# A state-space stage of an eight-core kernel: read-out, softplus and gate rearranged between the engines

## The chip, the cores and the metric

The kernel is one program on the 8 cores of one Trainium2 chip. Each core computes 2 of the 16 sequences, with no exchange between cores. A core has TensorE (PE), VectorE (DVE), ScalarE (ACT), GpSimd (POOL) and a sync engine that issues transfers (SP); each runs its own queue of instructions in order, and waits on semaphores. The metric is the device time of the slowest core in microseconds (us), as a median of several executions: 505.36 us before the change, from three runs between 505.16 and 506.06.

## The reference

The program is a stack of four attention-like layers and four feed-forward layers, each followed by a layernorm. The change touches one of them, the state-space layer (`_L2_attn_ref`), with 256 inner channels, 16 states, 2 sequences of 256 steps on a core:

```python
xz = jnp.einsum('bld,ed->bel', hidden_states, in_proj_w)
x, z = (xz[:, :D_INNER, :], xz[:, D_INNER:, :])
x_pad = jnp.pad(x, ((0, 0), (0, 0), (D_CONV - 1, 0)))
xc = sum((conv_w[None, :, k, None] * x_pad[:, :, k:k + L] for k in range(D_CONV)))
x = silu(xc + conv_b[None, :, None])
x_dbl = jnp.einsum('bld,ed->ble', xt, x_proj_w)          # dt_lo, Bm, Cm
delta = jax.nn.softplus(jnp.einsum('blr,dr->bld', dt_lo, dt_proj_w) + dt_proj_b)
A = -jnp.exp(A_log.astype(jnp.float32))
def step(h, inp):
    d_t, B_t, C_t, x_t = inp
    dA = jnp.exp(d_t[..., None] * A)
    h = dA * h + (d_t * x_t)[..., None] * B_t[:, None, :]
    y = jnp.einsum('bdn,bn->bd', h, C_t)
    return (h, y)
y = jnp.swapaxes(ys, 0, 1) + D * xt
y = y * silu(jnp.swapaxes(z, 1, 2))
return jnp.einsum('bld,md->blm', y, out_proj_w)
```

## The kernel before

The program runs eight stages one after the other, each in a block of its own; in the profiled execution the state-space stage (`selective_scan`) lies between 287 and 376 us. The 256 inner channels are NCH = 2 chunks k of 128 partitions; the 512 tokens of a core (2 sequences of T = 256) lie along the free axis, so a tile is 128x512. Names of this stage carry the prefix `m_` in the profile.

The order on every engine is that of the code, written by hand:

- **Projections.** PE computes x (banks 4 and 7) and z (banks 5 and 6) as four groups of three products (helper lines L62 to L64). For each chunk DVE makes the four taps of the convolution (L1938 the first, L1941 three more), ACT applies silu to z (`sz`, L1839) and to x (`xt`, L1842), PE projects both chunks of `xt` to dt, B and C (L1887), ACT copies dt (L1844) and B and C (L1845, L1846) out of the bank, DVE keeps the low part of B and C (L1947), PE projects dt back to 256 channels (L1891, into banks 4 and 7).
- **The next stage's setup.** `ahead` lets each engine do its part of the setup of the next layer at a fixed place. SP loads two expert matrices of 512 KB and the router's weights. On DVE, between the convolution and L1947, stand two casts of those matrices (L769) and one of the router's weights, 128x8 (L771); POOL then subtracts (L777, L783).
- **Softplus.** With a = abs(v), softplus(v) is relu(v) + log(1 + exp(-a)), with a correction of the rounding of 1 + exp(-a). ACT makes abs (L1852), exp (L1855), relu (L1857) and log (L1860). DVE makes `one` = (en + 1) - 1 (L1951), relu + en (L1954), minus `one` (L1958), plus log = `delta` (L1962), and `dx` = delta x xt (L1965). The exponentials of a_log are made on ACT in two parts (L1847, L1862) and negated by DVE (L1971). Two memsets write zeros at the first step of each sequence into the two banks in which the decays will stand (L1969).
- **Scan.** 16 states x 2 chunks are NQ = 32 steps q. PE broadcasts row n of B and of C over the partitions (L1900, L1903), ACT makes the decay exp(delta x A) (L1870) and copies C (L1876), DVE makes the input dx x B (`dbu`, L1980) and the scan (L1990, `h`), POOL makes the read-out h x C (`hc`, L1832), PE adds it up over n in bank 5 or 6, one for each chunk, with a product by the identity (L1914).
- **Gate and output.** When all 32 sums are there (`sum_done`), DVE makes for each sequence s the two products and sums D x xt + y (L1995), and one product by `sz` over both chunks (L1998). PE adds the residual (helper line L88), projects the gated rows out (L1922), and the layernorm's tail follows: statistics (L288, L294, L297), a power on POOL (L109), the normalisation (L98), turns on PE (L118) and the two parts for the next stage (L113, L104).

`keep_running(bank, n)` issues n products of a constant tile (L277) whose results nobody reads. Such products stand in the tail of this stage before and after.

## Time and profile before

| | us |
|---|---|
| median of three runs | 505.36 |
| the profiled execution | 505.77 |
| its span on the slowest core, core 1 | 504.0 |
| spans of the other cores | 499.9 to 503.4 |
| span of core 4, to which one row below belongs | 501.8 |
| core 1: PE busy | 439.1 |
| core 1: DVE busy | 394.2 |
| core 1: ACT busy | 240.4 |
| core 1: POOL busy | 212.1 |

The profile is one execution, recorded on every core; rows are of core 1 unless they say otherwise. The span runs from the first to the last instruction; 1.8 us of the execution's time lie around it. A busy engine is not a bound: each stage has its own, and the rows below are of the state-space stage. A matrix product in fp32 appears as two PE records, and is one PE product in the code.

### The profile page before, as it was taken

Reading aid. Unit: us, or ns where it says so; the run is one execution under the profiler, and the core shown is the slowest. Engines: PE = TensorE matmul, PEld = TensorE weight load, DVE = VectorE, ACT = ScalarE, POOL = GpSimd, SP = SyncE. Lnnn points to the kernel's source line nnn. Section 1 sums busy time; section 2 is a strip of 40 time slices with the busy share of each in tenths; the row PEclk is TensorE's granted clock in tenths of the full one; section 3 lists DMA queues with packets and bytes.
Section 4 is the critical chain, followed back from the end, with each engine's and each line's share of the span. In section 5 each row is a group of like instructions: output and inputs, shape, how many; then the busy total and the mean of one; then the engine's idle time right before and its main releaser. Section 6 shows DMA issues by size and latency. Waiting matters only on the chain. (4 is left out here: it accounts for less than half of the span.)

```text
span 504.0 us, 6955 instructions; the slowest of 8 cores (499.9 to 504.0 us)
## 1 busy us (share of the span) xinstructions
PE 439.1 (87%) x2355; PEld 321.2 (64%) x2355; DVE 394.2 (78%) x778; ACT 240.4 (48%) x423; POOL 212.1 (42%) x198
## 2 busy tenths in 40 slices
PE   7979889879999998889999963988788999987883
PEld 5757657758888898767777721322256777756572
DVE  5897577677988864488888669999959888767893
ACT  2340955035355525177776257555407776250420
POOL 2783234244454432423553342777711565313221
PEclk9798989998999999999999975799999999997995
DMA  6730300400000000216220130000003220000000
GB/s 163 205 124 1 85 0 1 167 12 1 0 1 3 1 1 22 85 30 149 86 83 2 42 105 0 0 1 1 1 17 110 84 69 0 1 1 1 1 2 21
DMA packets 10876, 21.16 MB, mean 42 GB/s; under 512 B 3060, under 2 KB 5720, under 8 KB 10776
## 3 DMA queue, kind: packets, MB, share of 16 engines
q1 hardware_dynamic: 10376, 18.72, 12.1%
q0 software_dynamic: 320, 1.84, 1.6%
q8 instruction: 19, 0.31, 0.3%
q14 instruction: 17, 0.14, 0.1%
q10 hardware_dynamic: 144, 0.15, 0.1%
HBM read 20.44 MB, written 0.26 MB: 41 GB/s over the span
## 5 line engine op out<-in xcount | busy, mean ns | idle before, releaser
L1180 DVE TENSOR_TENSOR f_hl<-bank,f_hh 128x512 fp32r<-128x512 f32 x92 | 63.1, 689 | 4.1 <-ACT f_hh L918 1.7
L861 POOL TENSOR_TENSOR f_w_l<-f_w_in,f_w_h 128x1024 fp32r<-128x1024 f32 (+1 forms) x19 | 41.0, 2161 | 45.7 <-ACT f_w_h L887 45.7
L277 PE MATMUL bank<-still 128*128 128x256 bf16 x415 | 53.5, 286 | 2.3 <-PEq L251 1.2
L1171 DVE CAST f_hh<-bank 128x512 fp32r<-128x512 f32 x66 | 45.5, 690 | 11.4 <-ACT bank L909 6.6
L1832 POOL TENSOR_TENSOR m_hc<-m_h,m_cs 128x512 f32<-128x512 f32 x32 | 40.6, 1270 | 25.2 <-DVE m_h L1990 25.2
L277 PEld LDWEIGHTS bank<-still 128*128 128x128 bf16 x415 | 41.9, 103 | 10.4 <-issue 2.6
L874 POOL TENSOR_TENSOR f_acc<-f_acc,f_tmp 128x512 f32<-128x512 f32 x20 | 25.8, 1291 | 53.3 <-DVE f_tmp L1132 53.3
L1914 PE MATMUL bank<-m_hc,idF 128*128 128x512 f32 x64 | 38.5, 698 | 8.6 <-POOL m_hc L1832 8.5
L62 PE MATMUL bank<-f_hh,f_w_h 128*128 128x512 f32 x92 | 40.9, 445 | 4.3 <-DVE f_hl L1180 4.3
L1372 POOL TENSOR_TENSOR a_up_in<-a_up_in 128x256 f32<-128x256 f32 x32 | 24.0, 761 | 48.0 <-DVE a_up_in L1667 47.8
L909 ACT ACTIVATE bank<-bank 128x512 f32<-128x512 f32 x52 | 30.1, 584 | 24.2 <-PE bank L958 24.2
L1990 DVE TENSOR_TENSOR_SCAN m_h<-bank,m_dbu 128x512 f32<-128x512 f32 x32 | 38.9, 1217 | 0.0
L64 PE MATMUL bank<-f_hl,f_w_h 128*128 128x512 f32 x92 | 36.6, 398 | 0.0
L63 PE MATMUL bank<-f_hh,f_w_l 128*128 128x512 f32 x92 | 36.3, 395 | 0.0
L1870 ACT ACTIVATE bank<-m_delta,m_a 128x510 f32<-128x510 f32 x32 | 22.1, 690 | 24.0 <-DVE m_h L1990 23.7
L909 ACT ACTIVATE bank<-bank,f_b 128x512 f32<-128x512 f32 x40 | 26.2, 659 | 15.0 <-PE bank L958 14.2
L1554 PE MATMUL bank<-a_va,a_pt 128*128 128x65 f32 x256 | 30.9, 275 | 0.0
L1554 PEld LDWEIGHTS bank<-a_va,a_pt 128*128 128x128 f32 x256 | 29.8, 192 | 0.9
L1404 ACT ACTIVATE a_pt<-bank 128x512 f32<-128x512 f32 x32 | 18.7, 594 | 24.4 <-PE bank L1539 24.4
L1914 PEld LDWEIGHTS bank<-m_hc,idF 128*128 128x128 f32 x64 | 10.7, 204 | 29.1 <-POOL m_hc L1832 26.0
L1678 DVE TENSOR_REDUCE a_negm<-bank 128x2 f32<-128x512 f32 x32 | 22.1, 689 | 6.5 <-PE bank L1513 5.9
L62 PEld LDWEIGHTS bank<-f_hh,f_w_h 128*128 128x128 f32 x92 | 17.3, 188 | 14.8 <-DVE f_hl L1180 6.8
(389 smaller groups left out, 1133.5 us busy)
## 6 DMA issues: line engine op xcount, KB each, us to landing
f_w_in<-in_f_w SPq DMA_DIRECT2D x19, 512.0 KB, 3.6
a_up_in<-in_a_up SPq DMA_DIRECT2D x5, 512.0 KB, 8.7
f_w_in<-in_f_w SPq DMA_DIRECT2D x8, 256.0 KB, 4.7
m_sel<-in_m_sel POOLq DMA_DIRECT2D x1, 1024.0 KB, 8.8
f_sel<-in_f_sel POOLq DMA_DIRECT2D x3, 256.0 KB, 7.9
a_fw_in<-in_f_w SPq DMA_DIRECT2D x1, 576.0 KB, 3.8
a_cs<-in_a_cs SPq DMA_DIRECT2D x2, 256.0 KB, 7.9
a_wout<-in_a_wout SPq DMA_DIRECT2D x1, 512.0 KB, 11.5
```

Of the source, the lines that this page charges most:

```text
L62: nc.tensor.matmul(out, wh, xh, start=start, stop=False)
L63: nc.tensor.matmul(out, wl, xh, start=False, stop=False)
L64: return nc.tensor.matmul(out, wh, xl, start=False, stop=stop)
L277: self.nc.tensor.matmul(bank[:, 0:T], self.still[:, 0:P], self.still[:], start=True, stop=True)
L861: pool.tensor_tensor(w_l[:, e % WR, :], w_in[:, e % RAW, :], w_h[:, e % WR, :].bitcast(F32), ALU.subtract).then_inc(w_low, 1)
L909: act.activation(hidden, hidden, act_fn, bias=b1[:, k:k + 1] if biases else 0.0).then_inc(h_act, 1)
L1171: v.tensor_copy(hh[:, k % HR, :], hidden).then_inc(h_high, 1)
L1180: v.tensor_tensor(hl[:, k % HR, :], hidden, hh[:, k % HR, :].bitcast(F32), ALU.subtract).then_inc(h_split, 1)
L1554: m = nc.tensor.matmul(out, pt[:, n % NP, k * T + t * P:k * T + (t + 1) * P], va[:, k, h, :], start=(k == 0), stop=(k == KC - 1))
L1832: pool.tensor_tensor(hc[:, q % RC, :], h[:, q % RH, :], cs[:, n % 2, :], ALU.mult).then_inc(hc_done, 1)
L1914: nc.tensor.matmul(ps[bY[k]][:], self.idF[:], hc[:, q % RC, :], start=(n == 0), stop=(n == NST - 1)).then_inc(sum_done, 1)
L1990: v.tensor_tensor_scan(h[:, q % RH, :], dA[q % RA], dbu[:, q % RD, :], 0.0, ALU.mult, ALU.add).then_inc(h_done, 1)
```

## The change

- D x xt is no longer made by DVE at the end: ACT builds a diagonal matrix of D for each chunk (`diag`), and PE multiplies `xt` by it as the first product of the sum over the states.
- The first tap of the second chunk's convolution is made by ACT (`first_tap`), at the head of its queue.
- The exponentials of a_log are one instruction, ahead of the copies of dt, B and C. In place of the second part a one-column exponential stands (`loads_exp`).
- relu is made by DVE, out of the bank, and the order of the softplus sum is another. The zeros and the negation stand earlier.
- The last read-out product (q = 31) is made by DVE instead of POOL.
- The gate is one product out of the bank for each chunk and sequence, and the output projection goes chunk by chunk.
- 12, 12 and 6 constant products (`keep_running`) stand ahead of the two x projections and of the dt projection.

```diff
             def gpsimd(pool, ahead):
-                for q in range(NQ):
+                for q in range(NQ - 1):
...
             def scalar(act, ahead):
+                act.wait_ge(xz_ps, NCH)
+                act.activation(cv[:, 1, :], ps[bX[1]][:], ACT.Copy, scale=cw[:, 1, KCONV - 1:KCONV]).then_inc(first_tap, 1)
...
+                for k in range(NCH):
+                    act.activation(diag[:, k, :], self.idF[:], ACT.Copy, scale=cvec[:, k, 2:3]).then_inc(diag_done, 1)
...
+                act.activation(am[:], a_log[:], ACT.Exp).then_inc(a_exp, 1)
                 act.wait_ge(dbl_ps, 1)
...
-                act.activation(am[:, 0, :], a_log[:, 0, :], ACT.Exp)
...
-                for k in range(NCH):
-                    act.activation(rl[:, k, :], ps[bDP[k]][:], ACT.Relu, bias=cvec[:, k, 1:2]).then_inc(rl_done, 1)
...
-                act.activation(am[:, 1, :], a_log[:, 1, :], ACT.Exp).then_inc(a_exp, 1)
+                act.activation(loads_exp[:], cvec[:, 0, 0:1], ACT.Exp)
...
             def tensor(pe, ahead):
                 for k in range(NCH):
+                    self.keep_running(ps[bC[1]], 12)
                     pe.wait_ge(xt_done, k + 1)
...
+                self.keep_running(ps[bC[1]], 6)
                 pe.wait_ge(dt_kept, 1)
...
+                pe.wait_ge(diag_done, NCH)
+                for k in range(NCH):
+                    nc.tensor.matmul(ps[bY[k]][:], diag[:, k, :], xt[:, k, :], start=True, stop=False)
...
-                    pe.wait_ge(hc_done, q + 1)
-                    nc.tensor.matmul(ps[bY[k]][:], self.idF[:], hc[:, q % RC, :], start=(n == 0),
+                    if q < NQ - 1:
+                        pe.wait_ge(hc_done, q + 1)
+                    else:
+                        pe.wait_ge(last_read, 1)
+                    nc.tensor.matmul(ps[bY[k]][:], self.idF[:], hc[:, q % RC, :], start=False,
...
-                for s in range(S):
-                    pe.wait_ge(y_done, s + 1)
-                    for t in range(KC):
-                        for k in range(NCH):
+                for k in range(NCH):
+                    for s in range(S):
+                        pe.wait_ge(y_done, k * S + s + 1)
+                        for t in range(KC):
...
             def vector(dve, ahead):
-                    link(v.tensor_scalar(dst, src, cw[:, k, KCONV - 1:KCONV], None, ALU.mult))
+                    if k == 0:
+                        link(v.tensor_scalar(dst, src, cw[:, k, KCONV - 1:KCONV], None, ALU.mult))
+                    else:
+                        dve.wait_ge(first_tap, 1)
...
+                dve.wait_ge(a_exp, 1)
+                v.tensor_scalar(am[:], am[:], -1.0, None, ALU.mult).then_inc(a_neg, 1)
+                for k in range(NCH):
+                    dve.wait_ge(ab_done, k + 1)
+                    v.tensor_scalar(rl[:, k, :], ps[bDP[k]][:], cvec[:, k, 1:2], 0.0, ALU.add, ALU.max).then_inc(rl_done, 1)
...
-                    v.tensor_tensor(rl[:, k, :], rl[:, k, :], en[:, k, :], ALU.add).then_inc(sp_step, 1)
...
-                    v.tensor_tensor(rl[:, k, :], rl[:, k, :], one[:, k, :], ALU.subtract).then_inc(sp_step, 1)
+                    v.memset(dA[k][:, 0:NB:T], 0.0)
+                    v.tensor_tensor(rl[:, k, :], rl[:, k, :], one[:, k, :], ALU.add).then_inc(sp_step, 1)
...
-                dve.wait_ge(sum_done, NQ)
-                for s in range(S):
-                    cols = slice(s * T, (s + 1) * T)
-                    for k in range(NCH):
-                        m = v.scalar_tensor_tensor(y[:, k, cols], xt[:, k, cols], cvec[:, k, 2:3], ps[bY[k]][:, cols],
-                                                   ALU.mult, ALU.add)
-                    link(m)
-                    v.tensor_tensor(y[:, :, cols], y[:, :, cols], sz[:, :, cols], ALU.mult).then_inc(y_done, 1)
+                dve.wait_ge(c_kept, NST)
+                dve.wait_ge(sum_done, NQ - RC)
+                dve.wait_ge(h_done, NQ)
+                v.tensor_tensor(hc[:, (NQ - 1) % RC, :], h[:, (NQ - 1) % RH, :], cs[:, (NST - 1) % 2, :],
+                                ALU.mult).then_inc(last_read, 1)
+                for k in range(NCH):
+                    dve.wait_ge(sum_done, NQ - NCH + k + 1)
+                    for s in range(S):
+                        cols = slice(s * T, (s + 1) * T)
+                        v.tensor_tensor(y[:, k, cols], ps[bY[k]][:, cols], sz[:, k, cols], ALU.mult).then_inc(y_done, 1)
```

Where instructions stand now. First PE's queue between the last group of the z projection (L64) and the first broadcasts of B and C (L1900 and L1903 before, L1905 and L1908 after):

```order
-L1887 MATMUL bank<-m_xt,m_xp_w 128x512 x2
-L1891 MATMUL bank<-m_dbl,m_dt_w 128x512 x2
...
+L277 MATMUL bank<-still 128x256 x12
+L1891 MATMUL bank<-m_xt,m_xp_w 128x512
+L277 MATMUL bank<-still 128x256 x12
+L1891 MATMUL bank<-m_xt,m_xp_w 128x512
+L277 MATMUL bank<-still 128x256 x6
+L1896 MATMUL bank<-m_dbl,m_dt_w 128x512 x2
```

Constant products stand before each projection; the second dozen stands between the two x projections.

ACT's queue from the start of the stage, before:

```order
L1839 ACT_TABLE_LOAD
L1839 ACTIVATE m_sz<-bank 128x512 x2
L1842 ACTIVATE m_xt<-m_cv,m_cvec 128x512 x2
L1844 ACTIVATE m_dbl<-bank 32x512
L1845 ACTIVATE m_bc<-bank 32x512
L1846 ACTIVATE m_bc_hi<-bank 32x512
L1847 ACT_TABLE_LOAD
L1847 ACTIVATE m_a<-m_a_log 128x16
```

and after:

```order
L1840 ACTIVATE m_cv<-bank,m_cw 128x512
L1843 ACT_TABLE_LOAD
L1843 ACTIVATE m_sz<-bank 128x512 x2
L1845 ACTIVATE m_diag<-idF,m_cvec 128x128 x2
L1848 ACTIVATE m_xt<-m_cv,m_cvec 128x512 x2
L1849 ACT_TABLE_LOAD
L1849 ACTIVATE m_a<-m_a_log 128x32
L1851 ACTIVATE m_dbl<-bank 32x512
L1852 ACTIVATE m_bc<-bank 32x512
L1853 ACTIVATE m_bc_hi<-bank 32x512
```

The tap stands ahead of the first table load, the diagonals ahead of `xt`, and the second table load ahead of the copies of dt, B and C.

DVE's queue from the low part of B and C to the inputs of the scan, before:

```order
L1947 TENSOR_TENSOR m_bc<-bank,m_bc_hi 32x512
L1951 TENSOR_SCALAR m_one<-m_en 128x512 x2
L1954 TENSOR_TENSOR m_relu<-m_relu,m_en 128x512 x2
L1958 TENSOR_TENSOR m_relu<-m_relu,m_one 128x512 x2
L1962 TENSOR_TENSOR m_delta<-m_relu,m_log 128x512 x2
L1965 TENSOR_TENSOR m_dx<-m_delta,m_xt 128x512
L1969 MEMSET bank 128x2 x2
L1971 TENSOR_SCALAR m_a<-m_a 128x32
L1965 TENSOR_TENSOR m_dx<-m_delta,m_xt 128x512
L1980 TENSOR_TENSOR m_dbu<-m_dx,bank 128x512 x2
```

and after:

```order
L1965 TENSOR_SCALAR m_a<-m_a 128x32
L1968 TENSOR_SCALAR m_relu<-bank,m_cvec 128x512 x2
L1971 TENSOR_SCALAR m_one<-m_en 128x512
L1973 TENSOR_TENSOR m_one<-m_en,m_one 128x512
L1971 TENSOR_SCALAR m_one<-m_en 128x512
L1973 TENSOR_TENSOR m_one<-m_en,m_one 128x512
L1977 MEMSET bank 128x2
L1978 TENSOR_TENSOR m_relu<-m_relu,m_one 128x512
L1977 MEMSET bank 128x2
L1978 TENSOR_TENSOR m_relu<-m_relu,m_one 128x512
L1982 TENSOR_TENSOR m_delta<-m_relu,m_log 128x512
L1984 TENSOR_TENSOR m_dx<-m_delta,m_xt 128x512
```

The two relus joined DVE's queue; the negation left its place between the two `dx`, and each `delta` is now followed by its own `dx`.

## Rows read from the trace of the kernel before

**Rows 1.** Windows, core 1: us, busy us (instructions) per engine, PE clock, DMA

```profile
287.00:310.50 23.50, 12.02 (x24) 5.28 (x24) 17.28 (x27) 16.46 (x24) 6.10 (x6) 0.67 0.26 78
310.50:365.00 54.50, 45.90 (x88) 14.87 (x88) 53.83 (x63) 28.49 (x46) 39.34 (x31) 0.89 0.00 1
```

**Rows 2.** Timeline, PE's projections: start, us, engine, line, operation, count [idle before <-releaser]

```profile
289.79 0.40 PE L64 MATMUL bank<-XL,m_wh 128*128 128x512 f32 x1
...
292.03 1.12 PE L1887 MATMUL bank<-m_xt,m_xp_w 128*128 128x512 f32 x2 [1.84 <-ACT m_xt L1842]
...
295.04 2.07 PE L1887 MATMUL bank<-m_xt,m_xp_w 128*128 128x512 f32 x2 [1.88 <-ACT m_xt L1842]
...
297.79 3.78 PE L1891 MATMUL bank<-m_dbl,m_dt_w 32*128 32x512 f32 x4 [0.68 <-ACT m_dbl L1844]
...
371.64 1.47 PE L277 MATMUL bank<-still 128*128 128x256 bf16 x12
```

**Rows 3.** Windows of one us: PE's granted clock is the third number from the end

```profile
295.00:296.00 1.00, 0.96 (x1) 0.50 (x2) 1.00 (x2) 0.00 (x0) 1.00 (x1) 0.50 0.00 0
...
322.00:323.00 1.00, 1.00 (x3) 0.55 (x4) 0.51 (x2) 0.96 (x2) 0.91 (x1) 0.89 0.00 0
```

**Rows 4.** Timeline, ACT's instructions from the start of the stage to relu

```profile
287.11 1.28 ACT L1839 ACT_TABLE_LOAD   x1 [0.72 <-PEq L251]
...
289.52 1.30 ACT L1839 ACTIVATE m_sz<-bank 128x512 f32<-128x512 f32 x2 [1.13 <-PE bank L64]
...
294.26 0.72 ACT L1842 ACTIVATE m_xt<-m_cv,m_cvec 128x512 f32<-128x512 f32 x1 [2.28 <-DVE m_cv L1941]
...
297.14 0.59 ACT L1844 ACTIVATE m_dbl<-bank 32x512 f32<-32x512 f32 x1 [2.16 <-PE bank L1887]
...
301.60 0.69 ACT L1852 ACTIVATE m_abs<-bank,m_cvec 128x512 f32<-128x512 f32 x1 [0.43 <-PE bank L1891]
...
303.23 1.25 ACT L1857 ACTIVATE m_relu<-bank,m_cvec 128x512 f32<-128x512 f32 x2
```

**Rows 5.** Timeline, DVE's instructions from the second chunk's taps to the first scan

```profile
291.92 2.31 DVE L1941 SCALAR_TENSOR_TENSOR m_cv<-bank,m_cw,m_cv 128x510 f32<-128x510 f32 x3
...
298.98 0.68 DVE L1947 TENSOR_TENSOR m_bc<-bank,m_bc_hi 32x512 fp32r<-32x512 f32 x1 [1.32 <-ACT m_bc_hi L1846]
...
302.84 0.94 DVE L1951 TENSOR_SCALAR m_one<-m_en 128x512 f32<-128x512 f32 x2 [3.18 <-ACT m_en L1855]
...
306.45 1.29 DVE L1962 TENSOR_TENSOR m_delta<-m_relu,m_log 128x512 f32<-128x512 f32 x2
...
308.60 0.69 DVE L1965 TENSOR_TENSOR m_dx<-m_delta,m_xt 128x512 f32<-128x512 f32 x1
...
310.51 1.22 DVE L1990 TENSOR_TENSOR_SCAN m_h<-bank,m_dbu 128x512 f32<-128x512 f32 x1
```

**Rows 6.** Timeline, the cast of the router's weights and POOL's products of the setup

```profile
294.92 5.01 POOL L777 TENSOR_TENSOR f_w_l<-f_w_in,f_w_h 128x1024 fp32r<-128x1024 f32 x2 [6.03 <-DVE f_w_h L769]
...
295.35 2.31 DVE L771 CAST f_wrh<-f_wr_in 128x8 fp32r<-128x8 f32 x1
```

**Rows 7.** The same cast on core 4

```profile
298.92 1.76 DVE L771 CAST f_wrh<-f_wr_in 128x8 fp32r<-128x8 f32 x1 [0.93 <-DMA f_rank<-in_f_rank]
```

**Rows 8.** Timeline, the end of the stage on all engines

```profile
363.78 2.49 POOL L1832 TENSOR_TENSOR m_hc<-m_h,m_cs 128x512 f32<-128x512 f32 x2 [0.45 <-DVE m_h L1990]
...
365.10 2.35 PE L1914 MATMUL bank<-m_hc,idF 128*128 128x512 f32 x4 [0.58 <-POOL m_hc L1832]
...
367.49 0.87 DVE L1995 SCALAR_TENSOR_TENSOR m_gated<-m_xt,m_cvec,bank 128x256 f32<-128x256 f32 x2 [2.67 <-PE bank L1914]
...
369.14 1.16 PE L1922 MATMUL bank<-m_out_w,m_gated 128*128 128x128 f32 x8 [0.83 <-DVE m_gated L1998]
...
371.85 0.49 DVE L288 BATCH_NORM_STATS2 m_stats<-bank 128x6 f32<-128x128 f32 x2 [0.36 <-PE bank L1922]
...
372.74 0.72 DVE L98 TENSOR_SCALAR X<-bank,m_meanvar,m_rstd 128x128 f32<-128x128 f32 x2
...
373.64 0.73 DVE L98 TENSOR_SCALAR X<-bank,m_meanvar,m_rstd 128x128 f32<-128x128 f32 x2 [0.18 <-POOL m_rstd L109]
```

More of the change, by code:

```diff
@@ L1800, in main @@
             dbu, h, hc, cs = (sb(n, [P, k, NB]) for n, k in (("dbu", RD), ("h", RH), ("hc", RC), ("cs", 2)))
-            y = sb("gated", [P, NCH, NB])
+            y, diag, loads_exp = sb("gated", [P, NCH, NB]), sb("diag", [P, NCH, P]), sb("loads_exp", [P, 1])
             bX, bZ, bDBL, bDP, bB, bC, bY = (4, 7), (5, 6), 0, (4, 7), (0, 1), (2, 3), (5, 6)
@@ L1818, in main @@
             one_done, sp_step, delta_done = sem("one_plus_exp"), sem("softplus_step"), sem("softplus_done")
+            first_tap = sem("first_tap")
+            diag_done, last_read = sem("diagonal_ready"), sem("last_readout")
             y_done, chain, a_exp, a_neg = sem("gated_ready"), sem("dve_chain"), sem("a_exp"), sem("a_negated")
@@ L1924, in tensor @@
                                                  start=False, stop=(t == KC - 1 and k == NCH - 1))
-                    m.then_inc(tail[s].y_ps, 1)
+                        if k == NCH - 1:
+                            m.then_inc(tail[s].y_ps, 1)
                 self.keep_running(ps[bB[0]], 12)
@@ L1951, in vector @@
                     v.tensor_scalar(one[:, k, :], en[:, k, :], 1.0, 1.0, ALU.add, ALU.subtract).then_inc(one_done, 1)
+                    dve.wait_ge(one_done, k + 1)
+                    v.tensor_tensor(one[:, k, :], en[:, k, :], one[:, k, :], ALU.subtract).then_inc(sp_step, 1)
                 for k in range(NCH):
                     dve.wait_ge(rl_done, k + 1)
-                    v.tensor_tensor(rl[:, k, :], rl[:, k, :], en[:, k, :], ALU.add).then_inc(sp_step, 1)
-                for k in range(NCH):
-                    dve.wait_ge(one_done, k + 1)
                     dve.wait_ge(sp_step, k + 1)
-                    v.tensor_tensor(rl[:, k, :], rl[:, k, :], one[:, k, :], ALU.subtract).then_inc(sp_step, 1)
+                    v.memset(dA[k][:, 0:NB:T], 0.0)
+                    v.tensor_tensor(rl[:, k, :], rl[:, k, :], one[:, k, :], ALU.add).then_inc(sp_step, 1)
                 for k in range(NCH):
@@ L1962, in vector @@
                     v.tensor_tensor(delta[:, k, :], rl[:, k, :], lw[:, k, :], ALU.add).then_inc(delta_done, 1)
-                for k in range(NCH):
                     dve.wait_ge(delta_done, k + 1)
                     v.tensor_tensor(dx[:, k, :], delta[:, k, :], xt[:, k, :], ALU.mult).then_inc(dx_done, 1)
-                    if k == 0:
-                        dve.wait_ge(rl_done, NCH)
-                        for bank in dA:
-                            v.memset(bank[:, 0:NB:T], 0.0)
-                        dve.wait_ge(a_exp, 1)
-                        v.tensor_scalar(am[:], am[:], -1.0, None, ALU.mult).then_inc(a_neg, 1)
                 def inputs(q):
@@ L1990, in vector @@
                     v.tensor_tensor_scan(h[:, q % RH, :], dA[q % RA], dbu[:, q % RD, :], 0.0, ALU.mult, ALU.add).then_inc(h_done, 1)
-                dve.wait_ge(sum_done, NQ)
-                for s in range(S):
-                    cols = slice(s * T, (s + 1) * T)
-                    for k in range(NCH):
-                        m = v.scalar_tensor_tensor(y[:, k, cols], xt[:, k, cols], cvec[:, k, 2:3], ps[bY[k]][:, cols],
-                                                   ALU.mult, ALU.add)
-                    link(m)
-                    v.tensor_tensor(y[:, :, cols], y[:, :, cols], sz[:, :, cols], ALU.mult).then_inc(y_done, 1)
+                dve.wait_ge(c_kept, NST)
[8 more added lines that the diff above has]
+                        v.tensor_tensor(y[:, k, cols], ps[bY[k]][:, cols], sz[:, k, cols], ALU.mult).then_inc(y_done, 1)
                 for s in range(S):
```

## The prediction

> **What bounds the kernel now.** I read the windows by stage first [rows 1], then the timeline of the state-space stage engine by engine. The reader is to see that the stage has three parts with three limits. In the scan, 54.5 us long, DVE is busy for 53.83: nothing in the change alters what DVE does there per step, so that part can neither shrink nor grow by more than the 0.67 us that DVE stands. The front, 23.5 us, has no full engine (DVE 17.28, ACT 16.46, PE 12.02): it is a chain through all of them, and its end is the first scan at 310.51 [rows 5]. The end of the stage is a chain too, from the last scan to the last normalisation at 373.64 [rows 8]. So the question is when the first scan starts, and how long after the last scan the last normalisation comes.
>
> PE's granted clock matters in the front. The first x projection takes 1.12 us, the second, the same product, 2.07 [rows 2]; at 295 to 296 us the clock is 0.50 [rows 3], the 1.2 GHz level, after PE had stood idle 1.84 and 1.88 us around the one product [rows 2]. It is back at 2.4 GHz only at 322 [rows 3], in the scan. The two dt products take 3.78 us at the low level. A product at 1.2 GHz therefore occupies PE for 3.78 - 2.07 = 1.71 us before the next can follow, and at 2.4 GHz half of that, 0.86, and ends 1.12 after its start.
>
> **The front, part by part (times of core 1).**
>
> *ACT.* The table load was hidden, at 287.11, before the first product ended [rows 4]. Now the tap stands ahead of it and waits for the second projection (ready near 288.8: PE's last group ends at 290.19 [rows 2], and a group takes 0.7). A scaled copy of 128x512 out of a bank is not in the trace; the nearest rows are 0.59 (32x512 copy) and 0.65 (silu, 1.30 for two) [rows 4]; I take 0.60: to 289.4. The load, 1.28: 290.7. Two silu, 1.3: 292.0. Two diagonals of 128x128: below, half a wide copy would be 0.2 each; above, a whole one 0.6; I take 0.25, nearer the small end as the width is a quarter: 292.5. The first `xt`, 0.72: 293.2. It was there at 292.0 [rows 2], so this is 1.2 later. DVE drops one tap of about 0.75 and ends the second chunk at 293.5 instead of 294.23 [rows 5], so the second `xt` is ready at 294.2. Then the table load for exp, 1.28, and the exponential, 0.2: ACT is free at 295.7, before the copies need it.
>
> *PE.* If the clock stays at 2.4 GHz: twelve constant products take 1.47 [rows 2] and are done at 291.7, in idle time. The first x projection 293.25, occupying PE to 294.1; the second dozen, 1.3 net of the overlap, to 295.4; the second projection 295.4 to 296.5. The dozen thus delays the projection by 1.2 against `xt`, and the full clock gives back 0.95: dt, B and C are in the bank at 296.5 against 297.1, only 0.6 earlier. The dt copy, 0.59, to 297.15; six constant products lie beside it. The dt products at 2.4 GHz: done at 298.3 and 299.2, the second against 301.6 [rows 4]. This 2.4 us is the main gain, and it hangs on the clock.
>
> *DVE after that.* The low part of B and C comes after three copies at 298.4, to 299.1; the negation, 0.2, plus 0.1 (below); the first relu to 300.0; the second relu starts then. Before, ACT had both relus, 1.25, on its own way to the logarithm [rows 4], but DVE was the longer queue, and relu's 0.7 now joins it: relu 0.7; `one` and its difference for two chunks, each difference waiting for the one before, 2 x (0.46 + 0.66) = 2.25; memset and sum twice 1.5; `delta` and `dx` twice, each `dx` waiting for its own `delta`, 2.8 (0.6 to 0.7 each [rows 5]); two inputs 1.2; 8.5 in all. The first scan starts at 308.5, against 310.51: **2.0 us earlier**. The logarithm is ready near 303 and needed at 304.5, so ACT's saved relus buy nothing; the moved exponential takes 0.2 off DVE's path and no more.
>
> Bounds: a diagonal at 0.6 instead of 0.25 delays everything by 0.7 (gain 1.3); all dependent pairs without a gap and a free negation give 2.4.
>
> *A port.* The cast of 128x8 elements takes 2.31 us while POOL's two products run [rows 6]; 0.18 would fit its size, so it stands until POOL's first product ends. The negation is a small operation of the same kind. POOL starts 0.7 earlier than before, as DVE's casts do, and its 5.01 end near 299.2: the negation at 299.1 would stand 0.1, which is in the sum; were POOL as late as before, 0.8. The Trainium skill, "SBUF — State Buffer", section "Who interferes with whom", says that VectorE in a two-port mode and GpSimd exclude each other for a whole instruction. By that rule the front gains 2.0; without it 2.1. The trace agrees as far as the cast goes.
>
> **The scan.** Diagonal products, two of 1.12, run after the first broadcasts, in the several us in which PE waits for the first inputs. PE will again stand there, fall to 1.2 GHz, and catch up: 0 us, with the 0.67 us of DVE's idle time as the bound downwards.
>
> **The end.** PE was given the last read-out when POOL finished it, 363.78 + 2.49 = 366.27 [rows 8]. DVE ends its last scan at 364.8 and now makes the product itself, 0.69: 365.5. PE, started on the one before at 365.10, is free at 365.96 and ends the last sum at 367.1 instead of 367.45. The two residual products (half width each, together as one: 0.86) occupy PE to 367.8. The first chunk's gate products ran meanwhile; the second's, 0.43 each (L1995's pair is 0.87 [rows 8]), are done at 367.5 and 367.9. Before, DVE needed 4 products and 2 wide ones, 3.1 us, before and between PE's two groups. Now PE's 16 records run without a stop: 8 took 1.16 [rows 8], so about 0.125 each; the first sequence's output ends with the twelfth at 369.45, the second's at 369.95. Statistics of the first at 369.5; those of the second 0.89 later (371.85 to 372.74 [rows 8] is one such chain), 370.4, against 371.85. The last normalisation follows 1.79 after the second statistics as before: 372.2 against 373.64, **1.4 us earlier**. Bounds: 1.0 if PE's records keep the pace of a start-up (0.145), 1.5 if the statistics pack tighter. The layers after it do not change.
>
> **Sum.** 2.0 + 1.4 = 3.4. The profiled execution took 505.77, which gives 502.4; the median of the runs lies 0.41 below it: 502.0. With the bounds (2.3 to 3.9) the likeliest case's own range is 501.5 to 503.1.
>
> **The rivals.**
> 1. *The setup's transfer is late.* On core 4 the router's cast waited for its transfer until 298.92 and ended at 300.7 [rows 7]; DVE could not make the low part of B and C before, and the second relu would start at 302.3: first scan near 310.8, no gain in the front. The change moves no transfer. If the slowest core is such a one: 505.36 - 1.4 = 504.0. Against it: core 4 is 2.2 us shorter than core 1, whose cast did not wait [rows 6].
> 2. *The constant products don't hold the clock.* It is at 1.2 GHz from 295 on, as before [rows 3]. The rest of the second dozen takes twice as long, the second x projection ends at 297.7, the six products (1.3) run past the dt copy to 298.65, the dt products end at 302.4, 0.8 later than before; relu starts at 303.2 and the first scan is at 311.7, 1.2 late. With the end's 1.4: 505.2. For it: a gap of 1.5 us remains ahead of the first x projection; against it: before, PE stood 1.84 and 1.88 us with one product between [rows 2], and the second gap is gone now.
> 3. *Slower: 1.2 GHz before the first x projection.* The 24 constant products then stand at double price ahead of the real ones on PE: first projection 293.1 to 294.8, dozen to 297.4, second projection to 299.5, dt products to 304.2, second relu 305, first scan 313.5: 3.0 late, net 1.6, 507.0. It decides when the clock falls before 293.2. Against it: before, the first x projection still ran at 2.4 GHz behind its gap of 1.84 [rows 2].
> 4. *More:* the clock returns sooner in the scan, DVE's 0.67 goes, and the front's gaps cost less: 501.2.
>
> **Chances.** Forecast 0.57 (502.0); more 0.12 (501.2); late transfer 0.12 (504.0); clock not held 0.12 (505.2); slower 0.07 (507.0). The range from 501.0 to 504.4 leaves out the last two, 0.19. About 0.2%, 1.0 us, is what a measurement of this kernel can tell from no change. Faster by more than that: the first three, 0.81; within: 0.12; slower: 0.07.
>
> **What would show it.** In the changed profile: the second x projection at 1.12 and the two dt products near 2.0 us, with the clock at 1.0 up to 300; PE's second projection waiting not for `xt` but behind constant products; the first scan near 308.5 if the stage starts at 287; DVE without a pause from the low part of B and C to the first scan; the read-out sum's last record near 2.3 us after the last scan instead of 2.6, and 16 output records in one piece. Two dt products of 3.78 mean rival 2 or 3; a late L771's successor before the low part of B and C means rival 1. The forecast is wrong if ACT's diagonals or the tap cost far more than the copies near them, or if the later layers take the gain back, for instance by a fall of the clock where the next layer starts.

## The result, and the profile after

The changed kernel takes **501.86 us** (median of four executions, 501.10 to 503.0), against 505.71 for the kernel before beside it, 3.85 us less: ratio 0.9925 [0.9901, 0.9949]. Executions in which the cores of one die run at a lower granted clock are left out here and below (533.4 us for this kernel, with 0.81 to 0.84 on four cores). The profiled execution took 502.15, its slowest core, again core 1, 500.3 from first to last instruction (504.0 before). The forecast was 502.0.

Three intervals of every core carry the rest: the **front**, from the first tap on DVE to the first scan; the **scan**, to the end of the last one; the **end**, from there to the last low part of the layernorm (L104).

| | front | scan | end | the three |
|---|---|---|---|---|
| before, core 1 | 22.38 | 54.30 | 10.92 | 87.60 |
| before, all cores | 22.05 to 22.40 | 53.70 on three, 54.26 to 54.41 on five | 10.92 | |
| after, core 1 | 21.14 | 53.71 | 9.27 | 84.12 |
| after, other cores | 19.93 to 20.10 | 53.70 on six, 54.10 on one | 9.28 | 82.91 to 83.31 |

So on core 1 the front gave 1.24, the scan 0.59 and the end 1.65, about 3.5 in all. The first tap starts 0.12 earlier than before, and what follows the stage takes 128.21 us instead of 128.24: nothing is given back later. The windows, core 1, columns as in [rows 1], the first ending at the first scan:

```profile
287.00:309.15 22.15, 15.10 (x58) 8.05 (x58) 20.20 (x28) 16.47 (x25) 5.77 (x6) 0.91 0.30 83
309.15:363.00 53.85, 43.87 (x88) 13.74 (x88) 53.72 (x64) 28.43 (x45) 39.30 (x31) 0.94 0.00 1
```

In the front the clock's mean is 0.91 instead of 0.67. In the scan DVE stands for 0.13 us instead of 0.67 [rows 1].

PE's timeline on core 1, which answers to [rows 2]:

```profile
293.04 1.12 PE L1891 MATMUL bank<-m_xt,m_xp_w 128*128 128x512 f32 x2 [1.64 <-ACT m_xt L1848]
294.00 1.47 PE L277 MATMUL bank<-still 128*128 128x256 bf16 x12
295.31 1.02 PE L1891 MATMUL bank<-m_xt,m_xp_w 128*128 128x512 f32 x2
296.17 0.82 PE L277 MATMUL bank<-still 128*128 128x256 bf16 x6
297.01 1.98 PE L1896 MATMUL bank<-m_dbl,m_dt_w 32*128 32x512 f32 x4
```

The second x projection stands behind the dozen, not for `xt`, and runs at full clock; the dt products take 1.98 instead of 3.78 and end at 299.0 (forecast 299.2). Windows of one us, core 1 (clock third from the end, as in [rows 3]), show the clock at 1.2 GHz when the scan starts and back in the window from 315, 6 us after the first scan; before it came back 11.7 us after it:

```profile
309.00:310.00 1.00, 0.71 (x2) 0.50 (x2) 1.00 (x2) 0.00 (x0) 0.00 (x0) 0.50 0.00 0
...
315.00:316.00 1.00, 1.00 (x3) 0.29 (x2) 1.00 (x2) 0.49 (x2) 0.56 (x2) 0.86 0.00 0
```

ACT on core 1, for [rows 4]:

```profile
288.71 0.69 ACT L1840 ACTIVATE m_cv<-bank,m_cw 128x512 f32<-128x512 f32 x1 [2.44 <-PE bank L64]
...
291.68 0.69 ACT L1845 ACTIVATE m_diag<-idF,m_cvec 128x128 f32<-128x128 f32 x2
...
297.58 0.59 ACT L1853 ACTIVATE m_bc_hi<-bank 32x512 fp32r<-32x512 f32 x1
```

The high part of B and C is ready at 298.17. Now DVE on core 1, for [rows 5] and [rows 6]:

```profile
293.24 0.68 DVE L769 CAST f_w_h<-f_w_in 128x1024 fp32r<-128x1024 f32 x1
294.20 2.71 DVE L769 CAST f_w_h<-f_w_in 128x1024 fp32r<-128x1024 f32 x1 [0.28 <-DMA f_w_in<-in_f_w]
297.16 2.44 DVE L771 CAST f_wrh<-f_wr_in 128x8 fp32r<-128x8 f32 x1 [0.25 <-DMA f_rank<-in_f_rank]
299.64 0.68 DVE L1962 TENSOR_TENSOR m_bc<-bank,m_bc_hi 32x512 fp32r<-32x512 f32 x1
300.35 0.18 DVE L1965 TENSOR_SCALAR m_a<-m_a 128x32 f32<-128x32 f32 x1
300.56 1.41 DVE L1968 TENSOR_SCALAR m_relu<-bank,m_cvec 128x512 f32<-128x512 f32 x2
...
309.15 1.22 DVE L2003 TENSOR_TENSOR_SCAN m_h<-bank,m_dbu 128x512 f32<-128x512 f32 x1
```

and POOL on the same core:

```profile
294.02 2.34 POOL L777 TENSOR_TENSOR f_w_l<-f_w_in,f_w_h 128x1024 fp32r<-128x1024 f32 x1 [5.24 <-DVE f_w_h L769]
296.99 2.34 POOL L777 TENSOR_TENSOR f_w_l<-f_w_in,f_w_h 128x1024 fp32r<-128x1024 f32 x1 [0.63 <-DVE f_w_h L769]
```

A transfer that came 0.28 us late on core 1 let POOL's first product start before the second cast. The cast, 0.69 alone, then took 2.71 and ended at 296.91, 0.55 us after POOL's product (296.36); the router's cast met the second product, took 2.44, and ended 0.3 us after it. The low part of B and C waited for DVE's own queue until 299.64, 1.5 us after its input was ready, and the first relu began 12.55 us after the first tap. On core 3 both casts of the expert matrices had begun before POOL did, and took 0.69 each. DVE there:

```profile
292.96 1.28 DVE L769 CAST f_w_h<-f_w_in 128x1024 fp32r<-128x1024 f32 x2
...
297.92 0.68 DVE L1962 TENSOR_TENSOR m_bc<-bank,m_bc_hi 32x512 fp32r<-32x512 f32 x1 [1.45 <-ACT m_bc_hi L1853]
298.63 0.41 DVE L1965 TENSOR_SCALAR m_a<-m_a 128x32 f32<-128x32 f32 x1
299.07 1.41 DVE L1968 TENSOR_SCALAR m_relu<-bank,m_cvec 128x512 f32<-128x512 f32 x2
```

and POOL:

```profile
293.73 5.02 POOL L777 TENSOR_TENSOR f_w_l<-f_w_in,f_w_h 128x1024 fp32r<-128x1024 f32 x2 [5.24 <-DVE f_w_h L769]
```

The negation, 0.18 when POOL is idle, takes 0.41 there and ends 0.3 us after POOL's two products (298.75). At the end of the stage, core 1, DVE for [rows 8]:

```profile
360.53 2.33 DVE L2003 TENSOR_TENSOR_SCAN m_h<-bank,m_dbu 128x512 f32<-128x512 f32 x2
362.99 0.69 DVE L2007 TENSOR_TENSOR m_hc<-m_h,m_cs 128x512 f32<-128x512 f32 x1
364.30 1.61 DVE L2013 TENSOR_TENSOR m_gated<-bank,m_sz 128x256 f32<-128x256 f32 x4 [0.62 <-PE bank L1925]
367.36 0.50 DVE L288 BATCH_NORM_STATS2 m_stats<-bank 128x6 f32<-128x128 f32 x2 [1.45 <-PE bank L1933]
...
369.17 1.60 DVE L98 TENSOR_SCALAR X<-bank,m_meanvar,m_rstd 128x128 f32<-128x128 f32 x4
```

and PE:

```profile
363.14 1.98 PE L1925 MATMUL bank<-m_hc,idF 128*128 128x512 f32 x4 [0.59 <-POOL m_hc L1834]
...
365.82 1.95 PE L1933 MATMUL bank<-m_out_w,m_gated 128*128 128x128 f32 x16
```

The 16 output records run in one piece, 1.95. The last normalisation ends at 370.77, 7.91 us after the last scan at 362.86; before it was 9.56 (374.37 - 364.81).

### The profile page after: what moved, and what is told of

It is laid out like the page before. It is cut to its first block and busy times, and to the rows that moved or that the text cites. A ratio compares the mean times of both kernels' runs of the same rounds, so it can differ in the third digit from the quotient of the medians.

```text
span 500.3 us, 7024 instructions; the slowest of 8 cores (493.6 to 500.3 us)
## 1 busy us (share of the span) xinstructions
PE 439.3 (88%) x2389; PEld 322.7 (64%) x2389; DVE 396.1 (79%) x778; ACT 240.6 (48%) x424; POOL 210.6 (42%) x197
## 5 line engine op out<-in xcount | busy, mean ns | idle before, releaser
L277 PE MATMUL bank<-still 128*128 128x256 bf16 x445 | 57.2, 285 | 2.4 <-PEq L251 1.2
L1171 DVE CAST f_hh<-bank 128x512 fp32r<-128x512 f32 x66 | 45.5, 690 | 11.5 <-ACT bank L909 7.5
L277 PEld LDWEIGHTS bank<-still 128*128 128x128 bf16 x445 | 44.8, 102 | 12.1 <-issue 4.1
L1834 POOL TENSOR_TENSOR m_hc<-m_h,m_cs 128x512 f32<-128x512 f32 x31 | 39.4, 1270 | 23.8 <-DVE m_h L2003 22.9
L1925 PE MATMUL bank<-m_hc,idF 128*128 128x512 f32 x64 | 36.9, 668 | 10.0 <-POOL m_hc L1834 10.0
L64 PE MATMUL bank<-f_hl,f_w_h 128*128 128x512 f32 x92 | 36.6, 397 | 0.0
## 6 DMA issues: line engine op xcount, KB each, us to landing
a_wout<-in_a_wout SPq DMA_DIRECT2D x1, 512.0 KB, 10.9
```

The lines of the kernel that those rows point to most:

```text
L64: return nc.tensor.matmul(out, wh, xl, start=False, stop=stop)
L277: self.nc.tensor.matmul(bank[:, 0:T], self.still[:, 0:P], self.still[:], start=True, stop=True)
L1171: v.tensor_copy(hh[:, k % HR, :], hidden).then_inc(h_high, 1)
L1834: pool.tensor_tensor(hc[:, q % RC, :], h[:, q % RH, :], cs[:, n % 2, :], ALU.mult).then_inc(hc_done, 1)
L1925: nc.tensor.matmul(ps[bY[k]][:], self.idF[:], hc[:, q % RC, :], start=False, stop=(n == NST - 1)).then_inc(sum_done, 1)
```

## The experiments

"dt" is the time of the four dt records: 1.98 at 2.4 GHz, 3.78 at 1.2. "Single" times are one execution, the profiled one. The changed kernel's own executions ran from 501.1 to 504.2, so single times a few us apart do not rank two kernels. The intervals do, and the table counts on how many of the eight cores each was found, as another core is the slowest from execution to execution.

| kernel | us | dt | front | scan | end |
|---|---|---|---|---|---|
| before | 505.71 | 3.78 | 22.05 to 22.40 | 53.70 on 3, 54.26 to 54.41 on 5 | 10.92 |
| changed | 501.86 | 1.98 | 19.93 to 20.10 on 7, 21.14 on 1 | 53.70 on 7, 54.10 on 1 | 9.28 |
| no constants | 501.41 single | 1.98 on 6, 3.78 on 2 | 19.94 on 2, 20.83 to 21.35 on 6 | 53.70 on 7, 54.28 on 1 | 9.28 |
| relu on ACT | 500.18 single | 1.98 | 19.85 on 8 | 53.70 on 5, 54.07 to 54.10 on 3 | 9.28 |
| old gate | 504.17 single | 1.98 | 19.95 on 8 | 53.70 on 5, 54.10 on 3 | 10.55 |
| last read-out on POOL | 503.98 single | 1.98 | 19.94 on 2, 20.86 to 21.15 on 6 | 53.70 on 8 | 9.64 |
| constants alone, on before | 502.84 single | 1.98 | 20.90 on 8 | 53.70 on 6, 54.40 on 2 | 10.91 |
| negation and cast later, no constants | 501.87 single | 1.98 on 4, 3.78 on 4 | 19.11 on 4, 21.00 to 21.42 on 4 | 53.70 on 3, 54.30 to 54.40 on 5 | 9.28 |
| the same with 12 + 6 constants | 502.91 single | 1.98 on 6, 3.77 on 2 | 19.11 on 6, 21.5 on 2 | 53.70 on 3, 54.34 to 54.41 on 5 | 9.28 |
| no constants, tap on DVE | 504.77 single | 3.78 on 8 | 21.79 to 22.14 | 53.70 on 6, 54.14, 54.40 | 9.28 |
| the same with 24 + 6 constants | 499.49 single | 1.98 | 19.11 on 8 | 53.69 on 1, 54.19 to 54.40 on 7 | 9.28 |
| and 50 more | **499.12** | 1.98 | 19.11 on 8 | 53.70 on 6, 54.0 on 2 | 9.28 |

A "late" core is one on which a transfer of the setup came so late that the router's cast ran beside POOL's second product, and the low part of B and C waited for it.

The theory after the result: the front's gain comes from the clock that the constants hold, the end's from the gate, and DVE's queue of small operations beside POOL sets how much of the front's gain arrives. Rivals: ACT's tap alone holds the clock; relu on DVE is what costs; the last read-out brings the end's gain.

**No constants.** The changed kernel without its 30.

```diff
-                    self.keep_running(ps[bC[1]], 12)
                     pe.wait_ge(xt_done, k + 1)
...
-                self.keep_running(ps[bC[1]], 6)
```

> The changed kernel without its 30 constant products. Measured from the first tap of the convolution on DVE to the first scan, the changed kernel takes 19.93 us on seven cores and 21.14 on core 1; the kernel before takes 22.4. Theory (the constant products hold PE's clock): the two dt products go back from 1.98 us to about 3.78, the second abs ends 0.4 to 1.7 us later, and the first scan comes 20.2 to 21.4 us after the first tap. Rival (the second dozen only delays the second x projection by 1.2 us and the clock matters little): 19.9 or less. Nothing else moves: end of the stage 9.3 us from the last scan.

PE on core 2, where the clock held:

```profile
293.05 2.22 PE L1890 MATMUL bank<-m_xt,m_xp_w 128*128 128x512 f32 x4 [2.96 <-ACT m_xt L1848]
296.30 1.98 PE L1894 MATMUL bank<-m_dbl,m_dt_w 32*128 32x512 f32 x4 [1.03 <-ACT m_dbl L1851]
```

and on core 4, where it fell:

```profile
293.31 2.65 PE L1890 MATMUL bank<-m_xt,m_xp_w 128*128 128x512 f32 x4 [2.97 <-ACT m_xt L1848]
296.64 3.78 PE L1894 MATMUL bank<-m_dbl,m_dt_w 32*128 32x512 f32 x4 [0.68 <-ACT m_dbl L1851]
```

The forecast of 3.78 on the dt products missed on six cores of eight: without constants the clock stays there. ACT's longer queue makes the first `xt` later and the second earlier, so both projections run back to back, with one gap instead of two. The constants make it eight of eight. Of the six cores with a longer front, two had lost the clock and four were late. The constants also cost: without them the second abs ends 10.98 us after the first tap instead of 11.70. But that does not reach the scan. On core 7 DVE shows why:

```profile
297.21 0.68 DVE L1960 TENSOR_TENSOR m_bc<-bank,m_bc_hi 32x512 fp32r<-32x512 f32 x1 [0.72 <-ACT m_bc_hi L1853]
297.92 1.13 DVE L1963 TENSOR_SCALAR m_a<-m_a 128x32 f32<-128x32 f32 x1
299.08 1.41 DVE L1966 TENSOR_SCALAR m_relu<-bank,m_cvec 128x512 f32<-128x512 f32 x2
```

The low part came 0.7 us earlier after the first tap than in the changed kernel, but the negation took 1.13 and ended at 299.05, again 0.3 us after POOL's products (293.75 + 5.02 = 298.77). The front is 19.94 either way: POOL seems to pin it, which the kernel with the negation moved (below) tests.

**relu on ACT again.**

```diff
+                for k in range(NCH):
+                    act.activation(rl[:, k, :], ps[bDP[k]][:], ACT.Relu, bias=cvec[:, k, 1:2]).then_inc(rl_done, 1)
...
-                    dve.wait_ge(ab_done, k + 1)
-                    v.tensor_scalar(rl[:, k, :], ps[bDP[k]][:], cvec[:, k, 1:2], 0.0, ALU.add, ALU.max).then_inc(rl_done, 1)
```

> The changed kernel with relu back on ACT, between exp and log. Theory (DVE's queue is the bound from the low part of B and C to the first scan, and relu's move is a cost): DVE has 1.4 us less; log comes 1.25 later, and bounds the first scan at 19.8 us after the first tap: 0.1 to 0.2 earlier on cores whose router cast is early, 1.3 earlier on a core whose cast is late. Rival (ACT is the bound, the move was a gain): the first scan 1.25 us later, 21.2.

DVE on core 2, one of the four cores whose router's cast ended late:

```profile
297.74 2.34 DVE L771 CAST f_wrh<-f_wr_in 128x8 fp32r<-128x8 f32 x1 [0.36 <-DMA f_rank<-in_f_rank]
300.12 0.68 DVE L1964 TENSOR_TENSOR m_bc<-bank,m_bc_hi 32x512 fp32r<-32x512 f32 x1
300.83 0.18 DVE L1967 TENSOR_SCALAR m_a<-m_a 128x32 f32<-128x32 f32 x1
300.93 0.42 DVE L1970 TENSOR_SCALAR m_one<-m_en 128x512 f32<-128x512 f32 x1
```

The low part is as late as on the changed kernel's core 1 (11.63 us after the first tap), and yet the front is 19.85 on all eight cores, as expected. ACT's way to the logarithm is now the longer one and hides the late cast. So relu on DVE costs 0.1 us on a good core and 1.3 on one with a late cast.

**The old gate.** The diagonals and the two PE products go, and DVE's four products and two wide ones and the old order of the output projection return.

```diff
-                    nc.tensor.matmul(ps[bY[k]][:], diag[:, k, :], xt[:, k, :], start=True, stop=False)
...
+                dve.wait_ge(sum_done, NQ)
+                for s in range(S):
+                    cols = slice(s * T, (s + 1) * T)
+                    for k in range(NCH):
+                        m = v.scalar_tensor_tensor(y[:, k, cols], xt[:, k, cols], cvec[:, k, 2:3], ps[bY[k]][:, cols],
+                                                   ALU.mult, ALU.add)
```

> The changed kernel with the gate of before: D x xt on DVE, sequence by sequence, no diagonal products, the output projection by sequence; the last read-out stays on DVE. From the last scan's end to the end of the stage the kernel before takes 10.93 us and the changed one 9.28. Theory: the gate carries most of it, 10.6 us here (0.35 of the 1.65 belongs to the last read-out). Rival: the last read-out carries it, 9.6 or less. The front: the first x silu no longer waits for two diagonals, so up to 0.6 us shorter than 19.93.

The end is 10.55: the gate is worth 1.27 of the 1.64. Without the diagonals everything up to abs comes 0.57 earlier, their price on ACT. The expectation gave the front up to 0.6 of this, but it is again 19.95: the negation begins 10.32 us after the first tap instead of 10.9 and ends at 11.32 all the same, 0.3 us after POOL's products.

**The last read-out on POOL.**

```diff
-                for q in range(NQ - 1):
+                for q in range(NQ):
```

> The changed kernel with the last read-out product back on POOL. Theory (PE, busy with the sum before, hides all but a third of a us): 9.6 us from the last scan's end to the end of the stage, against 9.28. Rival (the read-out is the whole gain of the end): 10.5 or more. Front and scan unchanged.

POOL at the end, on the slowest core (5):

```profile
363.22 2.49 POOL L1834 TENSOR_TENSOR m_hc<-m_h,m_cs 128x512 f32<-128x512 f32 x2 [0.45 <-DVE m_h L2000]
```

The end is 9.64, 0.36 longer. With the gate's 1.27 that is the whole 1.64. The slower time (503.98) is not the read-out's: the slowest core has the same late front as the changed kernel's core 1 (21.14), its end is 0.36 longer, and its first tap comes 1.40 us later (289.41 against 288.01). Six cores are late here.

**The constants alone,** on the kernel before.

```diff
+                    self.keep_running(ps[bC[1]], 12)
                     pe.wait_ge(xt_done, k + 1)
...
+                self.keep_running(ps[bC[1]], 6)
                 pe.wait_ge(dt_kept, 1)
```

> The kernel before with only the 12, 12 and 6 constant products ahead of the two x projections and the dt projection. The kernel before takes 22.4 us from the first tap to the first scan. Theory (the clock): the second x projection ends about 1.0 earlier, the two dt products take 1.98 instead of 3.78, and the first scan comes 20.9 us after the first tap (20.4 to 21.4). Rival (constant products don't matter): 22.4. Scan and end of the stage as before: 53.7 to 54.4 and 10.9.

PE on the slowest core (6):

```profile
296.46 1.12 PE L1888 MATMUL bank<-m_xt,m_xp_w 128*128 128x512 f32 x2 [0.57 <-ACT m_xt L1842]
...
298.26 1.98 PE L1893 MATMUL bank<-m_dbl,m_dt_w 32*128 32x512 f32 x4
```

The front falls from 22.39 (22.05 on the best core) to 20.90 on all cores, 1.5 us where it was longest. This is what the held clock gives on the old order. The rest of the largest gain in the front, 2.46, is 1.0 by difference, and is put down to the rearrangement of ACT and DVE; the kernel with the tap on DVE and no constants (next) has most of that rearrangement without the clock, and its front, 21.79 to 22.14, is 0.25 to 0.6 under 22.39. The two shares do not simply add up.

**No constants, tap on DVE.** To see whether back-to-back projections are what held the clock above, the tap goes back to DVE.

```diff
-                act.activation(cv[:, 1, :], ps[bX[1]][:], ACT.Copy, scale=cw[:, 1, KCONV - 1:KCONV]).then_inc(first_tap, 1)
```

> The kernel of e1 with the first tap of the second chunk back on DVE. The first x silu is then ready about 1 us earlier and the second 0.7 later, so the two x projections stand apart again (4.1 and 6.9 us after the first tap) instead of one behind the other at 5.0. Theory (in e1 the clock holds on six cores because PE stands still once instead of twice ahead of the dt products): the clock falls on all or nearly all cores, dt products 3.78, first scan about 22. Rival (the clock in e1 holds for another reason, such as luck): dt products 1.98 on most cores, first scan 19.9 to 20.5.

PE on core 1:

```profile
293.53 1.13 PE L1887 MATMUL bank<-m_xt,m_xp_w 128*128 128x512 f32 x2 [1.88 <-ACT m_xt L1845]
296.50 1.74 PE L1887 MATMUL bank<-m_xt,m_xp_w 128*128 128x512 f32 x2 [1.85 <-ACT m_xt L1845]
298.93 3.77 PE L1891 MATMUL bank<-m_dbl,m_dt_w 32*128 32x512 f32 x4 [0.68 <-ACT m_dbl L1848]
```

Two gaps again, and the clock is lost on all eight cores; the front is back at 21.79 to 22.14. So it was the tap on ACT that kept the clock on six cores of eight without constants (on four of eight in the next kernel), a path that the prediction had not seen.

**Negation and router's cast behind the relus.** The two small operations that POOL holds are put behind the second relu, without constants.

```diff
-                dve.wait_ge(a_exp, 1)
-                v.tensor_scalar(am[:], am[:], -1.0, None, ALU.mult).then_inc(a_neg, 1)
                 for k in range(NCH):
                     dve.wait_ge(ab_done, k + 1)
                     v.tensor_scalar(rl[:, k, :], ps[bDP[k]][:], cvec[:, k, 1:2], 0.0, ALU.add, ALU.max).then_inc(rl_done, 1)
+                self.router_cast()
+                dve.wait_ge(a_exp, 1)
+                v.tensor_scalar(am[:], am[:], -1.0, None, ALU.mult).then_inc(a_neg, 1)
```

> The kernel of e1 (no constant products) with the router's cast and the negation behind the two relus on DVE. In e1 the second abs ends earlier than in the changed kernel, yet the first scan stands at 19.94 on the good cores. Theory (the negation, and the cast, wait for the end of POOL's product, and pin the queue at 11.3 us after the first tap): relu no longer waits, and the first scan comes 19.2 us after the first tap on every core whose clock holds, whenever the setup's transfer lands (19.0 to 19.4). Rival (something else pins 19.94, or the wait moves with the two instructions): 19.9 or more, and 21.1 with a late transfer.

DVE on core 4, a core that kept the clock:

```profile
300.68 0.16 DVE L772 CAST f_wrh<-f_wr_in 128x8 fp32r<-128x8 f32 x1
300.75 0.17 DVE L1970 TENSOR_SCALAR m_a<-m_a 128x32 f32<-128x32 f32 x1
...
320.18 0.69 DVE L1995 TENSOR_TENSOR m_dbu<-m_dx,bank 128x512 f32<-128x512 f32 x1 [0.59 <-PE bank L1906]
```

The cast takes 0.16 instead of up to 2.6, and the front is 19.11, 0.83 less: the pin was POOL. On the good cores of the kernel without constants the router's cast had ended (8.75 us after the first tap) before the low part could start (9.47), so this 0.83 is the negation's wait; on a late core the two together make 2.0 (21.14 to 19.11). Core 3 had the late transfer too, and also has 19.11. But 0.6 to 0.7 is lost again in the scan, on every core that kept the clock: 11.5 us after the first scan DVE stands 0.59 us for a broadcast of B that PE, at 1.2 GHz until 11.9 us after the first scan, had not made. On the other four the clock fell before dt.

**The same with one dozen.** 12 constants before the first projection and 6 before dt.

> The changed kernel with the second dozen of constant products left out, and the cast and the negation behind the two relus. Theory: x projections one behind the other as in e1, the first dozen and the six hold the clock on all eight cores, where e1 lost it on two: 19.2 us from the first tap to the first scan on all cores, 82.2 us for the stage. Rival (the clock needs the second dozen): dt products of 3.78 on some cores, and 20.8 or more there.

The expectation of eight cores missed: six kept the clock; cores 1 and 3 did not and set the time. One dozen is not enough for all of them.

**Two dozen; two dozen and fifty; the changed kernel again.** 24 constants before the first projection, where PE waits anyway, none between the two, 6 before dt. One kernel also fills PE's wait behind dt:

```diff
-                    self.keep_running(ps[bC[1]], 12)
+                    if k == 0:
+                        self.keep_running(ps[bC[1]], 24)
...
+                self.keep_running(ps[bC[1]], 50)
```

> The kernel of e9 without the 50 products. Theory: first scan at 19.1 us after the first tap on all cores, as PE now stands only 0.5 us ahead of the x projections, where e7 with one dozen lost the clock on two cores; the scan 53.7 or 54.4, by whether the clock is back within 7.6 us of the first scan. Rival (the clock needs constant products between the x projections too): dt products of 3.78 on some cores, first scan past 21 there.

> The changed kernel with the cast and the negation behind the two relus, the 24 constant products all ahead of the first x projection, the six as before, and 50 more between the dt products and the first broadcast. In all runs so far the scan lasts 53.7 us where PE's clock is back at 2.4 GHz within 7.6 us of the first scan, and 54.1 to 54.4 where it comes later than 11. Theory: the clock holds on all cores up to the scan and through it, 19.1 us from the first tap to the first scan, 53.7 for the scan, 9.3 for the end, 82.1 for the stage on every core, and the kernel 0.8 to 1.5 us under the changed one. Rival (the clock's return in the scan has nothing to do with the scan's length, or the 50 products delay the broadcasts): 54.3, or a first scan past 20, and no gain over the changed kernel.

> The changed kernel unchanged, timed in the same rounds. Ratio to the kernel before 0.990 to 0.995; first tap to first scan 19.9 us on cores whose router cast is early and 20.9 to 21.1 on the others, the number of which changes from run to run.

PE on core 3, the slowest of the kernel with fifty:

```profile
291.49 2.79 PE L277 MATMUL bank<-still 128*128 128x256 bf16 x24
294.61 2.22 PE L1895 MATMUL bank<-m_xt,m_xp_w 128*128 128x512 f32 x4 [0.33 <-ACT m_xt L1851]
...
297.86 1.98 PE L1900 MATMUL bank<-m_dbl,m_dt_w 32*128 32x512 f32 x4 [0.37 <-ACT m_dbl L1854]
299.79 5.63 PE L277 MATMUL bank<-still 128*128 128x256 bf16 x50
```

and its windows at the start of the scan:

```profile
303.00:304.00 1.00, 1.00 (x12) 0.90 (x10) 1.00 (x3) 1.00 (x2) 0.00 (x0) 1.00 0.00 0
309.00:310.00 1.00, 0.56 (x2) 0.12 (x2) 1.00 (x2) 0.06 (x1) 0.00 (x0) 1.00 0.00 0
```

Here the first projection waits only 0.33 us after the constants, and all eight cores keep the clock: front 19.11 everywhere. Without the fifty, seven cores lose 0.5 to 0.7 in the scan; with them six never fall below 2.4 GHz (scan 53.70), and on two it falls 4.6 to 4.7 us after the first scan and is back at 11.4 to 11.6 (54.0). The expectation was 53.70 on all eight. The kernel with fifty takes **499.12** (498.35 to 499.40), ratio to before 0.9863 [0.9848, 0.9878]. The changed kernel beside it took 501.58, ratio 0.9928 [0.9908, 0.9947], with four cores late at 20.85 to 21.15. The intervals do not touch: 2.5 us better than the change, where 0.8 to 1.5 was expected, and 6.6 better than before. What the fifty add to the time is not shown: the kernel without them has one execution, 499.49.

## Why the prediction was right, and where its steps were not

The total is right (3.4 forecast, 3.6 in the profiled execution), but by terms that offset each other: on the slowest core the front gave 0.76 less than forecast, the scan 0.59 more and the end 0.25 more. How near the total came is therefore luck.

- **ACT's queue, right.** Forecast: first `xt` at 293.2, projection 293.25; measured 292.99 and 293.04. The tap was 0.69 against 0.60 (abs in [rows 4], also 128x512 out of a bank, has 0.69 and was the nearer row), the two diagonals together 0.57 to 0.60 against 0.5, silu less (1.08 against 1.3).
- **The clock, right in effect, incomplete in cause.** "This 2.4 us is the main gain, and it hangs on the clock": second projection 1.02, dt 1.98, on all cores. The constants alone give 1.5 of the front. But the forecast laid it to the constants only. With the tap on ACT and no constants the projections run back to back, and the clock held on six cores of eight in one kernel and four of eight in another.
- **The chain on DVE, mis-sized by 0.6.** "8.5 in all" from the second relu to the first scan was 7.9 (301.23 to 309.15 on core 1, 12.02 to 19.93 after the first tap on core 3). From start to start, relu took 0.66, `one` and its differences 2.13, the two sums 1.29, `delta` and `dx` twice 2.65, the inputs 1.19, against 0.7, 2.25, 1.5, 2.8 and 1.2. On seven cores the front's gain was therefore 2.1 to 2.5, not 2.0.
- **The port, right on good cores and missed where it counted.** "The negation, 0.2, plus 0.1": 0.41 on core 3, first relu 11.34 us after the first tap against 11.3 forecast. But I took the router's cast as it stood. On core 1 a 0.28 us late transfer put two casts behind POOL's products, the low part 1.5 us behind its input and the first relu 1.2 us later than on the good cores, which is in part rival 1 ("the setup's transfer is late"), by another path: not the wait for the transfer, but the POOL product that it let in front. Front 1.24 instead of 2.0. The Trainium skill, "SBUF — State Buffer", section "Who interferes with whom", says that VectorE in a two-port mode and GpSimd exclude each other for a whole instruction. The trace agrees: the negation took 0.18 us with POOL idle, 0.41 and 1.13 us where it began beside a product, and both of these ended 0.3 us after POOL's. Moving the two operations gave 0.83, and 2.0 on a late core.
- **"ACT's saved relus buy nothing", right, and short.** They cost 0.1 on good cores and 1.3 on late ones.
- **The scan, wrong.** "PE will again stand there, fall to 1.2 GHz, and catch up: 0 us." PE did fall to 1.2 GHz, but the clock came back 6.1 us after the first scan instead of 11.7, and the scan gave 0.59 on core 1, which is rival 4's mechanism. Over all core records of these runs the scan takes 53.70 where the clock is back within 7.6 us of the first scan or never fell, and 54.0 to 54.4 where it is back later than 11 us. Before, the latter was five cores of eight, after the change one. On every core of the longer kind DVE stands once, 11.5 us after the first scan, for 0.2 to 0.6 us, and on no core of the shorter kind.
- **The end, right in steps, 0.25 small.** 1.65 against 1.4. Last read-out sum 2.26 us after the last scan (forecast 2.3), output records at 0.122 (0.125 taken); the gate ended 3.05 after the last scan (3.1). The second sequence's statistics came 5.39 after the last scan instead of 5.6, which is most of the difference. The two halves, 1.27 and 0.36, were measured apart.

What stays open: why the transfers of the setup come late on one core in one execution and on four in another, with one kernel. No run changed the transfers. Nor did any run settle why, with the same program and the same gaps, some cores lose the clock and others do not, or why it comes back early in the scan on one core and late on another; the counts above are all that the runs say.

## What to carry to other kernels

An engine that executes in order can be pinned by its smallest operation: put small VectorE operations on SBUF that nobody needs yet behind the chain, not ahead of it, wherever GpSimd is in a long product. Constant products to hold TensorE's clock belong where it waits anyway, ahead of the first of several real products, not between them, and every core's clock has to be looked at, since the slowest one decides. Split a stage into intervals per core before explaining a difference: here 3.4 forecast and 3.6 measured hid three terms that were each off by 0.25 to 0.8.

## What the runs showed of the hardware

- A cast of 128x8 elements took 0.16 us with GpSimd idle and 0.2 to 2.6 us when begun beside one of its products of 2.3 to 2.9 us, by how much of the product was left; a cast of 128x1024, 0.69 alone, took 1.5 to 2.8 when begun behind the start of one. The negation of 128x32, begun 10.2, 10.3 or 10.9 us after the first tap, in three kernels, ended at 11.3 each time, 0.3 us after the second product. A subtraction of 32x512 out of a bank took 0.68 beside GpSimd as without it (core 3, 297.92).
- In a scan that DVE bounds, TensorE at 1.2 GHz up to 7.6 us after the first scan cost nothing; up to 11 or 12 us it cost 0.3 to 0.7, most of it at one wait of DVE for a broadcast, 11.5 us in.
- The same program with the same gaps (2.96 and 2.97 us ahead of the projections) kept the full clock on six cores and lost it on two. With 12, 12 and 6 constants the dt products took 1.98 on all cores of all six traces, with 24 and 6 on all cores of two.
